# Cross query and key placed by three strided transfers, one head per 32 partitions; three banks for scores, one for sums

### What is the reference?

```python
x = x + attn(layernorm(x))               # 16 heads of 16; 128 x 128 scores per head
x = x + xattn(layernorm(x), ctx, ctx)    # 16 heads of 8;  256 x 256 scores per head
x = x + ffn(layernorm(x))                # 32 experts and a shared one, gated, relu(h)^2
# xattn:
q, k, v = (split_heads(einsum('bsf,of->bso', t, W) + bias) for t, W, bias in ...)   # s: 256 columns of x
attn = softmax(einsum('bhqd,bhkd->bhqk', q, k) / sqrt(128))
out = einsum('bhqk,bhkd->bhqd', attn, v)
```

### What was edited?

The cross query and key now stand in one buffer `XQK`, with heads on 32 partitions each: on partition 32 i + 4 d + c lies part c of dimension d of head i of a group. Three transfers with a partition stride of 4 fill it. A score matmul reads 32 partitions; the matmul of `x2c`, which had a pair of heads on 512 columns, becomes two of one head on 256. The maxima's rows come in one transfer (`max_rows`, `xmax_rows`), after a copy that doubles the maxima, and a transfer resets these rows for the batch after the next. ScalarE and VectorE make the cross parts straight from PSUM. The self attention's stacks take 3 and 6 transfers in place of 6 and 7. Three banks take the maxima's scores, two those for Exp, one all the sums. The experts' input is split per batch by GpSimd, not in four blocks by ScalarE and VectorE. `ORDER` is another on all engines; its largest lag of cross steps is 4, before 5.

```diff
-    RING = {"score": 2, "exp": 2, "A": 1, "B": 1, "pv": 1, "xpv23": 1}
+    RING = {"score": 3, "exp": 2, "A": 1, "B": 1, "pv": 1}
...
-                elif name == "xk_rows":
...
-                    for c, ks in enumerate((xqk_hi, xqk_lo, xqk_hi)):
-                        sp.dma_start(XK3[side][32 * c:32 * c + 32, :, :], ks[:, 1, :]).then_inc(xk_placed, 16)
-                elif name == "xq_rows":
...
-                    sp.dma_start(XQ3[side][96:98], XQ3[side][98:100]).then_inc(xq_placed, 16)
-                    for c, qs in enumerate((xqk_hi, xqk_hi, xqk_lo)):
-                        for hh in range(4):
-                            r = 32 * c + 8 * hh
-                            sp.dma_start(XQ3[side][r:r + 8, :, hh, :],
-                                         qs[32 * hh:32 * hh + 32, 0, :]).then_inc(xq_placed, 16)
+                elif name == "xmax":
+                    after(sp, xmax_rows_done, b)
+                    sp.dma_start(XQK[side][11:P:16, :, 0, :], xmax_rows[:]).then_inc(xmax_placed, 16)
+                elif name == "x_reset" and b >= 2:
+                    after(sp, x2c_in, b - 2, 16, 15)
+                    sp.dma_start(XQK[side][11:P:16, :, 0, :], zero_rows[:]).then_inc(x_reset, 16)
+                elif name == "x_rows":
...
+                    after(sp, xqk_hi_done, b, 2, 1)
+                    sp.dma_start(XQK[side][0:P:4], xqk_parts[:, 0:3:2, :]).then_inc(x_placed, 16)
+                    after(sp, xqk_lo_done, b, 2, 1)
+                    sp.dma_start(XQK[side][1:P:4], xqk_parts[:, 0:4:3, :]).then_inc(x_placed, 16)
+                    sp.dma_start(XQK[side][2:P:4], xqk_parts[:, 1:3, :]).then_inc(x_placed, 16)
...
                 elif name == "xqk":
-                    after(act, xqk_full_done, b)
...
-                    nc.scalar.copy(xqk_hi[:].bitcast(F32R), xqk_full[:]).then_inc(xqk_hi_done, 1)
+                    after(act, xqk_in, b)
+                    after(act, x_placed, b - 1, 3, 2, 16)
+                    for k in range(2):
+                        nc.scalar.activation(xqk_parts[:, 2 * k, :].bitcast(F32R), Bk[:, k * D:(k + 1) * D], ACT.Identity,
+                                             bias=xqkb_sb[:, k:k + 1]).then_inc(xqk_hi_done, 1)
...
+                    if n == 15:
+                        after(dve, x1c_max, b, 16, 15)
+                        nc.vector.tensor_copy(xmax_twice[:].rearrange("p c (i a g) -> p (c i) a g", i=4, a=2),
+                                              xnegmax[:].rearrange("p c (i g) -> p (c i) g", i=4).unsqueeze(2)
+                                              .to_broadcast([P, 2 * 4, 2, 4])).then_inc(xmax_doubled, 1)
...
                 elif name == "x1c":
-
                     if n == 0:
-                        after(pe, xq_placed, b, 13, 12, 16)
-                        after(pe, xk_placed, b, 3, 2, 16)
+                        after(pe, x_placed, b, 3, 2, 16)
+                        after(pe, x_reset, b - 2, 1, 0, 16)
                     bank_free(pe, b, name, n)
-                    slot = bank_of[name, n, b]
+                    slot, g, at = bank_of[name, n, b], n // 4, slice(n % 4 * 32, n % 4 * 32 + 32)
                     for qt in range(NX):
-                        mm = pe.matmul(score_ring[slot][:, qt * D:(qt + 1) * D],
-                                       r(XQ3[side][:, n // 4, n % 4, qt * P:(qt + 1) * P]),
-                                       r(XK3[side][:, n // 4, :]), start=True, stop=True)
+                        mm = pe.matmul(score_ring[slot][:, qt * D:(qt + 1) * D], r(XQK[side][at, g, 0, qt * P:(qt + 1) * P]),
+                                       r(XQK[side][at, g, 1, :]), start=True, stop=True)
                     mm.then_inc(x1c_in, 1)
                 elif name == "x2c":
...
-                    pe.matmul(exp_ring[slot][:], r(XK3[side][:, g, kt * P:(kt + 1) * P]),
-                              r(XQ3[side][:, g, 2 * pair:2 * pair + 2, :]), start=True, stop=True).then_inc(x2c_in, 1)
+                    slot, g, at = bank_of[name, n, b], n // 4, slice(n % 4 * 32, n % 4 * 32 + 32)
+                    for kt in range(NX):
+                        mm = pe.matmul(exp_ring[slot][:, kt * D:(kt + 1) * D], r(XQK[side][at, g, 1, kt * P:(kt + 1) * P]),
+                                       r(XQK[side][at, g, 0, :]), start=True, stop=True)
+                    mm.then_inc(x2c_in, 1)
```

More of the change, by code:

```diff
@@ L155, in decoder_layer @@
         negmax = sb("negmax", [P, H])
-        max_hi = sb("max_hi", [H, T])
-        max_lo = sb("max_lo", [H, T])
+        max_twice = sb("max_twice", [P, 2 * H])
+        max_hi = sb("max_hi", [2 * H, T])
+        max_rows = sb("max_rows", [2 * H, T])
         probs = sb("probs", [P, H, T])
@@ L163, in decoder_layer @@
         x_bo = sb("x_bo", [P, D])
[L165 to L169, removed]
+        xqk_parts = sb("xqk_parts", [P, 4, D])
+        XQK = [sb(f"XQK{i}", [P, 4, 2, D]) for i in range(2)]
+        zero_rows = sb("zero_rows", [2 * H, D])
         XV1 = [sb(f"XV1_{i}", [P, NX, H, 32]) for i in range(2)]
         xnegmax = sb("xnegmax", [P, NX, H])
-        xmax_hi = sb("xmax_hi", [H, D])
-        xmax_lo = sb("xmax_lo", [H, D])
+        xmax_twice = sb("xmax_twice", [P, NX, 2 * H])
+        xmax_hi = sb("xmax_hi", [2 * H, D])
+        xmax_rows = sb("xmax_rows", [2 * H, D])
         xprobs = sb("xprobs", [P, NX, H, D])
@@ L210, in decoder_layer @@
         act2_hi = [K3[i // 2][:, i % 2 * 4:i % 2 * 4 + 4, :].rearrange("p a t -> p (a t)") for i in range(4)]
-        act2_lo = [XK3[i // 2][:, i % 2 * 2:i % 2 * 2 + 2, :].rearrange("p a t -> p (a t)") for i in range(4)]
+        act2_lo = [XQK[i // 2][:, i % 2].rearrange("p a t -> p (a t)") for i in range(4)]
         w_hi, w_lo = [[Q3[i][:, 2 * k:2 * k + 2].rearrange("p a b t -> p (a b) t") for i in range(2)] for k in range(2)]
-        x3_hi, x3_lo = [XQ3[i][:].rearrange("p a b d -> p (a b d)").rearrange("p (c t) -> p c t", c=2) for i in range(2)]
         zeros = sb("zeros", [P, 512], BF16)
@@ L218, in decoder_layer @@
         bank = [stack.enter_context(nc.psum_tensor(f"bank{i}", [P, 512], F32)) for i in range(8)]
-        score_ring, exp_ring, pv_bank, A, Bk = bank[0:2], bank[2:4], bank[4:6], bank[6], bank[7]
+        score_ring, exp_ring, pv_bank, A, Bk = bank[0:3], bank[3:5], bank[5], bank[6], bank[7]
         loaded_qkv = sem("loaded_qkv")
@@ L314, in step @@
                     for c, ks in enumerate((qk_hi, qk_lo, qk_hi)):
-                        for odd in range(2):
-                            r = 32 * c + 16 * odd
-                            sp.dma_start(K3[side][r:r + 16, :, :], ks[:, 2 + odd, :]).then_inc(k_placed, 16)
+                        sp.dma_start(K3[side][32 * c:32 * c + 32, :, :], ks[:, 2:4, :]).then_inc(k_placed, 16)
                 elif name == "q_rows":
@@ new lines, in step @@
+                            sp.dma_start(Q3[side][r:r + 16, :, odd, :],
+                                         qs[64 * odd:64 * odd + 64, 0:2, :]).then_inc(q_placed, 16)
+                elif name == "max":
+                    after(sp, max_rows_done, b)
+                    sp.dma_start(Q3[side][96:98], max_rows[:]).then_inc(max_placed, 16)
+                elif name == "xmax":
[5 more added lines that the diff above has]
+                elif name == "x_rows":
@@ L436, in step @@
                     after(pool, qk_hi_done, b)
-                    after(pool, q_placed, b - 1, 7, 6, 16)
-                    after(pool, k_placed, b - 1, 6, 5, 16)
+                    after(pool, q_placed, b - 1, 6, 5, 16)
+                    after(pool, k_placed, b - 1, 3, 2, 16)
                     nc.gpsimd.tensor_tensor(qk_lo[:].bitcast(F32R), qk_full[:], qk_hi[:], ALU.subtract).then_inc(qk_lo_done, 1)
@@ L445, in step @@
                     nc.gpsimd.tensor_tensor(x_bo[:], xres[:, b, :], bo_sb[:], ALU.add).then_inc(x_bo_done, 1)
[L446 to L450, removed]
-                                            ALU.subtract).then_inc(xqk_lo_done, 1)
                 elif name == "x3T":
+                    at = slice(b * T, b * T + T)
                     after(pool, x3T_now_done, b)
-                    nc.gpsimd.tensor_copy(x3T[:, :, bass.ds(b * T, T)], x3T_now[:]).then_inc(x3T_kept, 1)
+                    nc.gpsimd.tensor_copy(x3_hi[:, :, at].bitcast(F32R), x3T_now[:]).then_inc(x3_hi_done, 1)
+                    after(pool, x3_hi_done, b)
+                    nc.gpsimd.tensor_tensor(x3_lo[:, :, at].bitcast(F32R), x3T_now[:], x3_hi[:, :, at],
+                                            ALU.subtract).then_inc(x3_kept, 1)
                 elif name == "root":
@@ L522, in step @@
                     after(act, qk_lo_done, b - 1)
-                    after(act, q_placed, b - 1, 7, 6, 16)
-                    after(act, k_placed, b - 1, 6, 5, 16)
+                    after(act, q_placed, b - 1, 6, 5, 16)
+                    after(act, k_placed, b - 1, 3, 2, 16)
```

(111 more changed lines are left out.)

112 lines of the change are left out of this document (43 added, 69 removed).

### What does the profiler show before the change?

How to read it: one execution, slowest core, us unless ns; L and a number is a source line. 1 busy time by engine, 2 the same in 40 slices (tenths; PEclk the granted TensorE clock), 3 DMA queues, 4 the chain that set the end, 5 groups by cost and what they waited for, 6 DMA issues and landing times.

```text
span 998.4 us, 18915 instructions
## 1 busy us (share of the span) xinstructions
PE 874.2 (88%) x6141; PEld 701.7 (70%) x6144; DVE 583.5 (58%) x1333; ACT 425.1 (43%) x821; POOL 361.2 (36%) x510
## 2 busy tenths in 40 slices
PE   2467988988889898898898779999999999999997
PEld 1345666666666666666664438887989989999996
DVE  2336557877778776787665535644545555554544
ACT  1012555445554455554554253443444434443442
POOL 4011114234442344423433053364453433434341
PEclk9578999999999999999977799999999999999999
DMA  5122221222211222222212003343443453344432
GB/s 179 33 59 53 66 63 47 59 63 67 63 51 53 62 68 59 53 58 62 68 36 70 10 23 117 127 146 119 140 134 130 150 170 129 130 153 146 139 126 95
DMA packets 73153, 89.21 MB, mean 89 GB/s; under 512 B 10416, under 2 KB 55232, under 8 KB 73024
## 3 DMA queue, kind: packets, MB, share of 16 engines
q1 hardware_dynamic: 73056, 88.37, 29.2%
q0 software_dynamic: 32, 0.02, 0.0%
HBM read 59.23 MB, written 2.38 MB: 62 GB/s over the span
## 4 chain that ended last, share of the span: by engine, by line
PE 74%; DVE 11%; issue 8%; ACT 2%; SPq 2%; DMA 2%; POOL 1%; DVEq 0%; ACTq 0%; POOLq 0%
PE bank L1092 20%; PE bank L1080 18%; PE bank L926 8%; PE bank L1021 5%; PE bank L937 5%; PE bank L950 3%; PE bank L915 2%; PE bank L971 2%; PE bank L1029 2%; PE bank L991 2%; PE bank L1040 1%; PE bank L904 1%; PE bank L1003 1%; DMA xres<-x 1%; DVE xnegmax L749 1%
## 5 line engine op out<-in xcount | busy, mean ns | idle before, releaser
L1080 PE MATMUL bank<-XQ,Q 128*128 128x512 f32 x816 | 211.4, 394 | 4.0 <-DVE logits L804 1.1
L749 DVE TENSOR_REDUCE xnegmax<-bank 128x2 f32<-128x512 f32 x256 | 166.3, 685 | 76.7 <-PE bank L926 76.3
L1092 PE MATMUL bank<-Q,K 128*128 128x256 f32 x1088 | 201.9, 283 | 5.8 <-DVE XK L844 5.8
L550 ACT ACTIVATE xprobs<-bank 128x512 f32<-128x512 f32 x256 | 147.1, 597 | 116.4 <-PE bank L937 114.4
L821 DVE SCALAR_TENSOR_TENSOR xprobs<-bank,probs 128x512 f32<-128x512 f32 x136 | 94.0, 691 | 169.0 <-PE bank L1080 159.7
L1092 PEld LDWEIGHTS bank<-Q,K 128*128 128x128 f32 x1088 | 177.2, 189 | 20.1 <-issue 4.9
L605 ACT ACTIVATE K<-xprobs 128x512 fp32r<-128x512 f32 x136 | 86.1, 633 | 203.9 <-DVE xprobs L821 203.7
L1080 PEld LDWEIGHTS bank<-XQ,Q 128*128 128x128 f32 x816 | 143.6, 188 | 28.9 <-issue 3.5
L1092 PE MATMUL bank<-Q,XK 128*128 128x256 f32 x544 | 153.6, 282 | 0.0
L926 PE MATMUL bank<-XK,XQ 128*128 128x256 f32 x512 | 119.1, 333 | 31.9 <-issue 28.8
L476 POOL CAST Q<-w_sb 128x256 fp32r<-128x256 f32 x136 | 54.1, 398 | 213.2 <-PE bank L1092 207.8
(11 more groups left out here) (124 smaller groups left out, 995.5 us busy)
## 6 DMA issues: line engine op xcount, KB each, us to landing
probs<-gates_dram SPq DMA_DIRECT2D x68, 512.0 KB, 4.0
w_sb<-experts SPq DMA_DIRECT2D x68, 256.0 KB, 2.7
K<-qk_hi SPq DMA_DIRECT2D x64, 64.0 KB, 2.4
Q<-qk_hi SPq DMA_DIRECT2D x64, 64.0 KB
XQ<-xqk_hi SPq DMA_DIRECT2D x128, 32.0 KB
XK<-xqk_hi SPq DMA_DIRECT2D x32, 128.0 KB, 3.3
ctx<-ctx_in SPq DMA_DIRECT2D x16, 128.0 KB, 2.0
K<-qk_lo SPq DMA_DIRECT2D x32, 64.0 KB, 2.4
```

Source lines behind the costliest of these rows:

```text
L550: nc.scalar.activation(xprobs[:, kt, h:h + 2, :], exp_ring[slot][:] .rearrange("p (h t) -> p h t", h=2), ACT.Exp, scale=XSCALE).then_inc(x ...
L749: nc.vector.tensor_reduce(xnegmax[:, :, n], scores, AX.X, ALU.max, negate=True).then_inc(x1c_max, 1)
L1080: mm = pe.matmul(bank[4 + u][:], r(w[side][:, c, :]), r(xs[:, c, at:at + 512]), start=(i == 0), stop=(i == len(parts) - 1))
L1092: mm = pe.matmul(bank[tile // 2][:, (tile % 2) * D:(tile % 2 + 1) * D], r(a[u][:, t * P:(t + 1) * P]), r(w[side][:, 2:4, :]), start=False, ...
```

### How fast was the old version?

| | |
|---|---|
| time, median of 3 | 1004.77 us |
| profiled execution: its time, span | 1000.23 us, 998.4 us |
| TensorE busy | 874.2 us (88%) |
| VectorE busy | 583.5 us (58%) |
| ScalarE busy | 425.1 us (43%) |
| GpSimd busy | 361.2 us (36%) |
| chain that ended last: TensorE, VectorE, issue | 74%, 11%, 8% |

### What was predicted before the run?

TensorE and its waits were taken to set the pace in the attention stage. The terms -34 (queue), -8 and -10 (banks, shorter way, order) and +20 (narrow matmuls) sum to -32 us: 968 us, range 930 to 1000.

### What happened to the run time?

New time over old: 0.9739, so faster.

The changed kernel takes 976.81 us (median of 4 runs, 972.47 to 982.26) against 1004.12 us before: a ratio of 0.9739 (95% interval 0.9692 to 0.9785), 27 us less. The profiled execution has a span of 971.4 us (998.4 before) and a mean granted clock of 0.875 (0.949 before).

What follows compares the result with a forecast made beforehand.

Steps and rivals of the forecast that it cites:

- the transfer queue: Before the first cross score matmul: three transfers end TensorE's 2.15 us wait per batch, 34 us over 16 batches.
- filling and draining: Pipeline's start and end: third bank, shorter way from cross query to transfer and shallower order take 10 us off.
- The price of the narrow matmuls: Second cross scores: two 256-column matmuls per step cost up to 0.43 us, from 0.275; 40 us in all without overlap.
- its worst case: Small matmuls do not overlap, drain the array, lower the clock: 40 us and more added, about 1020 us; slower 0.14.
- Overlap of heads: Cross score matmuls on different groups of 32 partitions may overlap; half of 40 us counted, leaving 20 us added.
- Banks and order: Attention stage: third bank, shorter way from cross query and shallower order save 0.5 us per batch, plus 10 us.

### Why was the prediction right, and where its sum was not?

The forecast was 968 us with a range of 930 to 1000; 976.81 us was measured. The direction and its first reason held; two other terms were far off and nearly cancelled, which was luck.

**The main cause: the transfer queue, as forecast.** Placing the cross query and key took 16 transfers, a reset among them, each about 0.70 us of one queue, 11.2 us in all, and the first cross scores stood waiting at the end of it. The forecast for taking this away was 34 us: a wait of 2.15 us in each of 16 batches. With the query placed by three transfers and nothing else changed, the old kernel took 974.23 us, 30 us less: slightly more than the 27 us of the whole change. The other way round, the changed kernel with its three transfers cut into sixteen took 1137.83 us, because the maxima's rows, which its order has right behind the placement, then wait in the same queue; its clock fell as well, to 0.70 over the twelve periods from 0.83.

That 34 and 30 agree is in part luck. Waits of TensorE over twelve periods of the kernel before (L926 is the first cross scores; us, times, longest):

```profile
PE bank L926 <- issue: 21.4, 12, 2.5
```

With three transfers these 21.4 us are gone, but the twelve periods were only 7.2 us shorter: TensorE's clock was 0.93 in place of 0.99, and its busy time 349.0 us in place of 332.8. The rest of the profiled run's 20 us came from filling the pipeline (6.3 us) and from the last three batches (8.2 us), less 1.6 us lost in the experts; filling and draining the forecast had put in another term.

**The price of the narrow matmuls: wrong row, too small, and another mechanism.** The prediction said that splitting a matmul of 512 columns (0.275 us) into two of 256 (0.43 us) costs up to 40 us, of which overlap saves half. The 0.43 us had been read in a stretch in which the clock was down. Windows of the kernel before, the wait and the 4 us behind it:

```profile
326.00:329.00 3.00, 0.85 (x7) 0.78 (x7) 0.27 (x1) 0.99 (x3) 3.00 (x3) 1.00 0.28 41
329.00:333.00 4.00, 4.00 (x23) 3.98 (x22) 3.36 (x7) 2.69 (x6) 2.50 (x5) 0.57 0.22 59
```

TensorE was busy for 0.85 of 3 us, and then ran at 0.57 of full speed, mostly at the 1.2 GHz level. At the 2.4 GHz level the same kernel's chain has two of 256 columns in 0.24 us, and two of 512 in 0.46, or 0.23 each:

```profile
305.13 0.24 PE bank L926 x2
...
322.73 0.46 PE bank L937 x2
```

So the split itself costs next to nothing. What costs is the clock. In the changed kernel it was 0.85 between 300 and 400 us; TensorE had run cross scores on 32 partitions just before it fell. With the same order, counts and columns but 128 partitions read, it stayed at 1.00 and the kernel took 922.63 us, 54 us less, even without overlap of heads. So the step gave back 54 us, not 20. The prediction had a lower clock only in its worst case, beside a cost of small matmuls that the rows at 2.4 GHz do not show. Idle time is not the whole reason: with all heads on the same 32 partitions the clock fell after 3 us in which TensorE was busy for 2.85. Nor does reading 128 partitions always keep the clock: in the old order, which reads 128, it was 0.93 over the twelve periods once the query came by three transfers, and 0.89 with three score banks. What sets it is not settled beyond these runs.

**Overlap of heads: real, but worth little here.** In the changed kernel six first-score matmuls take 0.48 us; on 128 partitions four take 0.47. With all heads on the same 32 partitions four take 0.47 us too, so nothing overlaps, and the kernel took 973.31 us, no more than with overlap. But its clock was higher, 0.90 over the twelve periods against 0.83, so this compares two things at once. Batches of it with the changed kernel's mean clock, 0.83 or 0.84, took 31.0 and 31.4 us, against 30.7 with overlap: some half a microsecond a batch. Its batches at the full clock took 27.5 us, those on 128 partitions 27.4 us. No batch of the steady state had both overlap and the full clock, so what overlap would be worth there stays open. The Trainium skill's page "TensorEngine Tiling (Array Packing)", section "Theoretical Speedup", gives up to a factor of four for products over 32 rows or fewer; the trace agrees that matmuls overlap (six in 0.48 us), and the time shows little of it.

**Banks and order: too small.** Their term was 18 us: 8 for the period, 10 for filling and draining. Without the clock's fall the change gives 81 us (from 1004.17 to 922.63); 30 of them are what three transfers gave in the old order, so 51 are left for all the rest. That is the third bank and the shallower order, and also the shorter way from the cross query to its transfer, the fewer transfers of the self attention and the experts' input split by GpSimd, none of which was run by itself. The bank is a large part in the new order: two banks there cost 84 us at a clock of 0.96. In the old order three banks gained 9, with a clock of 0.89 in the profiled run against 0.99 before. The shallower order alone was not run, since it needs the new steps.

**The sum:** -30 for the queue, -51 for banks and order, +54 for the clock, -27 in all; it closes because the -51 is what was left over, and the -30 was measured in the old order with that order's own loss of clock. Forecast: -34, -18, +20, -32. The range held because the two wrong terms have opposite signs. The period of 32.35 us that the prediction read was also that of one batch with a fall of the clock in it; the mean over twelve is 31.3.

### What carries over to other kernels?

Count the issue time of small transfers on one queue like the time of an engine: sixteen at 0.70 us were 11 us of a period of 31, and merging twelve of them into three was worth 3% by itself. Before taking a matmul's price from a row, look at the granted clock of that very stretch; 0.43 us and 0.24 us were the same two matmuls at 1.2 and at 2.4 GHz. And when scores are packed on fewer partitions, read the clock of the stretch behind them: here reading all 128 took the same 0.24 us for two matmuls and kept the clock. The old layout had that, with zeros where nothing belongs; it was not run with the new order. In the old order it did not always keep the clock (0.93 once the query came by three transfers, 0.89 with three score banks), so the clock has to be read again after each change.

### What did the runs show of the hardware?

- The clock does not go by the busy share that the profile shows: 95.15 of 100 us busy at a mean of 0.83 (200 to 300 us, cross scores on 32 partitions), 94.56 of 100 busy at 1.00 (the same on 128 partitions), 98.75 of 100 busy at 0.93 (the same with all heads on one group of 32). The Trainium skill's page "TensorE: Matmul & The Clock Gate", Part 1, has the gate set by how busy the engine has been recently; busy as this profile counts it does not tell these stretches apart.
- With all cross scores on the same 32 partitions the same code ran some batches at a clock of 1.00 (27.5 us) and others at 0.83 or 0.84 (31 us), one after the other in one execution. Why it held in some is open.
- Heads on different groups of 32 partitions overlap in TensorE although nothing in the program asks for it: six matmuls of 256 columns in 0.48 us, where four on the same partitions take 0.47.
